# Two convolution layers in one kernel: the 1x1 input layer on row halves, conv preparations moved, conv matmuls shared out anew

## The chip, the cores and the metric

One NeuronCore of a Trainium2 chip. The metric is device time of the whole program in microseconds (us). The engines named here are PE (TensorE; PEld is its weight loading), DVE (VectorE), ACT (ScalarE), POOL (GpSimd) and SP (SyncE, which starts the DMAs). Each runs its own instructions in the order in which they were written and waits on semaphores of the others.

## The reference

```python
x = x + L0_conv(gn(x))   # x: 16 images, 32 channels, 96x96; 9x9 convolution, 32 to 32
x = x + L1_conv(gn(x))
# gn: group norm, 16 groups. L1_conv of an image:
x = conv2d(x, w_in, b_in)                    # 1x1, 32 to 64 channels: the input layer
f = rfft2(8x8 patches of x) * fft1
y = gelu(real and imaginary parts of f)
x = irfft2(complex(y) * fft2)                # back to 8x8 patches
x = gelu(depthwise 7x7 convolution(x) + b_dw)
x = conv2d(x, w_out, b_out)                  # 1x1, 64 to 32
```

## The kernel before, in words

A **pass** handles three images at once: the 9x9 convolution of image `it` (`conv_part`, L855), the spectral layer of image `it-1`, and the output layer of image `it-2`. There are 18 passes; in passes 2 to 14 all parts and the preparation of the next image are present. A pass is cut into 40 **steps** n, and each engine's program walks through the same 40 steps (`one_pass` of each engine). DVE and ACT (and SP) run the middle passes in a loop whose body is two passes, POOL in a loop of one pass; PE's passes are written out.

The convolution of an image is 12 **products** a = 0 to 11 (`ACCS`) of 27 matmuls each (L870), 324 in all, in two chunks of six products. `CONV_WEIGHT` (L79) and `CONV_TO` (L81) say how many of them PE issues in each step; `FINISH[a]` (L96) is the step in which product a is complete. Steps below 20 are walked one by one, and PE issues half of a step's conv matmuls before its other work and half behind. From step 20 on the steps go in **pairs** (`taken`, L89): in the even step n PE issues its conv matmuls, then forward(n), inverse(n), inverse(n+1), depthwise of both, forward(n+1), and the conv matmuls of step n+1 follow.

When a product is finished, DVE adds it into x1 (`add_product`, L687); after the last product of a chunk it also takes three statistics (L717). The data of product a+5 (`AHEAD`) is prepared at step `SPLIT[a]` (L99): a transform into `xt` by POOL (`transform` L398, for the first two products of a chunk) or DVE (L677), its high part by ACT (`split_high` L467), its low part by POOL (`split_low` L414). A new chunk needs more first: `normalise` (DVE, L653), `lean` (DVE, L668) and `mix_inner` (POOL, L388).

The spectral layer of group m (16 groups of 4 channels): forward transform on PE (`forward` L899, m = n-18), `scale_spectrum` on DVE (L719), `gelu_spectrum` on ACT (L497), `weigh` on POOL (L420), inverse transform on PE (`inverse` L913, m = n-20), copies into z by DVE (`to_z` L732) and ACT (`odd_to_z` L480), a DMA of side strips, depthwise matmuls on PE (`depthwise` L928, m = n-24), and `gelu_pixels` on ACT (L489). In a pair ACT runs gelu(n), both copies, both `gelu_pixels`, gelu(n+1); DVE runs add_product of the step ahead of scale(n), both copies, scale(n+1).

The input layer (L968) runs in steps 9 to 17, one unit a step: two matmuls of 128 rows (four image bands of 32 channels) against a block-diagonal table of 256 columns. Each float32 matmul appears as two records. DVE moves each unit's bank of 512 columns into `patches` (L757) and adds the bias. The four banks `two_ps` and `inv_ps` are used in turn, so a unit waits for the unit four before it. The output layer (`turn` L875, `turned_copy` L473, `project` L888, `add_out` L793) fills steps 0 to 9 and uses the same four banks. The first forward, in step 18, waits until all of `patches` is there.

```python
    return () if n % 2 else (n, n + 1)            # L93: pairs from step 20 on
    SPLIT.append(min(STEPS - 1, max([FINISH[_a] + (1 if (_a + AHEAD) % PARTS else 3), *SPLIT[-1:]])))  # L99
    mid = (hi, (lo + hi) // 2, hi)[len(steps)]    # L951: conv matmuls ahead of the step's other work
```

Of the kernel before, what the change touches and what calls it, by code (L numbers as in the profile page):

```python
# [19 lines left out]
ALU = mybir.AluOpType  # L20
# [51 lines left out]
WIN_STEP, DFT_STEP, IDFT_STEP, DW_STEP = 9, 18, 20, 24  # L72
# [6 lines left out]
CONV_WEIGHT = [20 if n == 0 else 3 if n < DFT_STEP else 16 if n < IDFT_STEP else 14 if n < DW_STEP  # L79
# [34 lines left out]
def build(nc, x, l0_weight, l0_bias, w_in, b_in, fft1, fft2, dw_taps, b_dw, w_out, b_out,  # L114
          c_dft, c_idft, c_ident, c_group, c_grid, out):
    ctx = ExitStack()
    with ctx:
# [17 lines left out]
        win = sb("win", [P, C2, BANDS])  # L135
# [69 lines left out]
        NWIN = BR * PAIRS // 2  # L205
# [18 lines left out]
        def win_units(n):  # L224

            return range(n - WIN_STEP, n - WIN_STEP + 1) if 0 <= n - WIN_STEP < NWIN else range(0)

# [22 lines left out]
        def new_chunks(it, n, conv, prep):  # L250

            return [(i, t // PARTS) for a in range(ACCS) if conv and FINISH[a] == n for i, t in target(it, a, prep) if t % PARTS == 0]

# [125 lines left out]
        def _(pool):  # L379
# [52 lines left out]
            def one_pass(it, conv, prep, spectral):  # L432
                last = it - 1
                for n in range(STEPS):
# [4 lines left out]
                    for i, s in new_chunks(it, n - 2, conv, prep):  # L439
                        mix_inner(i, s)  # L440
# [19 lines left out]
        def _(act):  # L460
# [84 lines left out]
            for q in range(BANDS):  # L545
                nc.scalar.activation(win[C * q:C * q + C, :, q], win_in[C * q:C * q + C, :], ACT.Copy).then_inc(win_laid, 1)
# [11 lines left out]
        def _(dve):  # L558
# [127 lines left out]

            def add_product(it, parity, a, half):  # L687
# [53 lines left out]
            def one_pass(it, parity, seen, conv, prep, spectral, output):  # L741
# [3 lines left out]
                for n in range(STEPS):  # L745
# [8 lines left out]
                    for w in (win_units(n) if spectral else ()):  # L754

                        dve.wait_ge(win_done, NWIN * last + w + 1)
                        v.tensor_tensor(patches[:, :, :].rearrange("p o (q t) -> p o q t", q=BANDS)[:, :, :, 2 * w:2 * w + 2],  # L757
                                        win_ps[w % 4][:, :].rearrange("p (t o q) -> p o q t", t=2, o=C2),
                                        bin_row[:, :].unsqueeze(2).unsqueeze(3).broadcast_to([P, C2, BANDS, 2]), ALU.add).then_inc(win_ready, 1)
# [86 lines left out]
        def _(pe):  # L846
# [99 lines left out]
            def one_pass(it, first, conv, prep, spectral, output):  # L946
                last = it - 1
                for n in range(STEPS):
# [9 lines left out]
                    for w in (win_units(n) if spectral else ()):  # L958

                        r = 2 * w // PAIRS  # L960
                        pe.wait_ge(xbn_ready, BR * last + r + 1)
                        if w >= 4:
                            pe.wait_ge(win_ready, NWIN * last + w - 3)
                        if w == 2 and output:
                            pe.wait_ge(out_ready, UNITS * last)
                        for t in (2 * w, 2 * w + 1):
                            j = t % PAIRS
                            done = mm(win_ps[w % 4][:, BANDS * C2 * (t % 2):BANDS * C2 * (t % 2 + 1)],  # L968
                                      xbn[:, r, 2 * j:2 * j + 2, :].rearrange("p a n -> p (a n)"),
# [113 lines left out]
```

## Time and profile before

| | us |
|---|---|
| median of 3 runs (lowest, highest) | 1812.28 (1811.53, 1813.46) |
| the profiled execution | 1815.23 |
| its span, first to last instruction | 1812.7 |
| PE busy in the span | 1673.6 (92%) |
| DVE / ACT / POOL busy | 1200.1 / 847.8 / 619.4 |

The span is divided in the rows below by stretches and engines. A time "at 786.64" is us from the start of the span. A row of a timeline has the start, the length from the start of its first to the end of its last instruction, engine, line, operation, count, and in brackets the idle time ahead of it and what ended it.

### The profile page before, as it was taken

What the parts mean: (1) busy time and instruction counts of PE and PEld (TensorE: products, weight loads), DVE (VectorE), ACT (ScalarE), POOL (GpSimd) and SP (SyncE); (2) the same over time, 40 slices, a digit from 0 to 9 for tenths busy, and PEclk for the clock granted to TensorE, in tenths of its full rate; (3) what the DMA queues carried; (4) which work ended last, traced back from release to release, by engine and by line L of the source; (5) the groups of instructions that cost most, each with busy time, mean ns of one, the idle gap of its engine ahead of it and who ended that gap; (6) DMA issues with size and microseconds to landing.
All of it is one profiled execution on the core that took longest, in us unless ns stands there. A gap on an engine that the chain in (4) does not pass through costs nothing.

```text
span 1812.7 us, 39586 instructions
## 1 busy us (share of the span) xinstructions
PE 1673.6 (92%) x14208; PEld 1449.2 (80%) x14208; DVE 1200.1 (66%) x2833; ACT 847.8 (47%) x1954; POOL 619.4 (34%) x683
## 2 busy tenths in 40 slices
PE   0499999999999999999999999999999999999986
PEld 0498888888888888888889788888978888888855
DVE  8848577584866758476684857668485765848472
ACT  1314536364353635535363544626354462645554
POOL 2334334142432414344242433424243342424130
PEclk9999999999999999999999999999999999999988
DMA  7121233323223332322334232233423333322232
GB/s 134 23 53 44 67 66 80 77 67 72 65 65 69 83 77 68 73 62 64 66 86 80 62 72 59 73 67 80 86 57 71 64 75 66 78 59 59 57 77 62
DMA packets 219803, 125.29 MB, mean 69 GB/s; under 512 B 118744, under 2 KB 217432, under 8 KB 217432
## 3 DMA queue, kind: packets, MB, share of 16 engines
q1 hardware_dynamic: 219608, 122.76, 31.1%
q8 instruction: 114, 1.87, 0.5%
q14 instruction: 81, 0.66, 0.1%
HBM read 23.59 MB, written 18.87 MB: 23 GB/s over the span
## 4 chain that ended last, share of the span: by engine, by line
PE 32%; issue 29%; POOL 18%; DVE 12%; ACT 4%; SPq 2%; DMA 2%; POOLq 1%; DVEq 0%; ACTq 0%
PE conv_ps L870 12%; POOL yg L424 11%; PE inv_ps L893 6%; PE dw_ps L941 4%; POOL x_lo L417 3%; PE two_ps L883 3%; DVE patches L757 3%; DVE st L649 2%; SPq L354 2%; PE two_ps L968 2%; ACT z L487 2%; DMA zside<-z 2%; PE inv_ps L968 1%; PE two_ps L910 1%; POOL xt L408 1%
## 5 line engine op out<-in xcount | busy, mean ns | idle before, releaser
L870 PE MATMUL conv_ps<-x_hi,taps_lo 128*128 128x288 f32 x1728 | 566.2, 328 | 0.0
L870 PE MATMUL conv_ps<-x_hi,taps_hi 128*128 128x288 f32 x1728 | 528.6, 306 | 23.0 <-DVE taps_lo L828 21.1
L870 PE MATMUL conv_ps<-x_lo,taps_hi 128*128 128x288 f32 x1728 | 529.0, 306 | 0.0
L424 POOL TENSOR_TENSOR yg<-yg,fft_col 80x576 f32<-80x576 f32 x256 | 292.6, 1143 | 487.7 <-ACT yg L501 487.7
L739 DVE COPY z<-inv_ps 64x288 f32<-64x288 f32 (+2 forms) x768 | 332.4, 433 | 58.5 <-PE inv_ps L923 38.8
L870 PEld LDWEIGHTS conv_ps<-x_hi,taps_hi 128*128 128x128 f32 x1728 | 327.8, 190 | 45.1 <-DVE taps_lo L828 21.2
L870 PEld LDWEIGHTS conv_ps<-x_lo,taps_hi 128*128 128x128 f32 x1728 | 327.8, 190 | 32.2 <-issue 31.4
L870 PEld LDWEIGHTS conv_ps<-x_hi,taps_lo 128*128 128x128 f32 x1728 | 327.4, 189 | 24.9 <-issue 19.1
L501 ACT ACTIVATE yg<-yg 80x576 f32<-80x576 f32 x256 | 175.2, 684 | 299.8 <-DVE yg L727 299.7
L487 ACT ACTIVATE z<-inv_ps 64x288 f32<-64x288 f32 (+2 forms) x768 | 302.0, 393 | 23.1 <-PE inv_ps L923 4.4
L417 POOL TENSOR_TENSOR x_lo<-xt,x_hi 128x288 fp32r<-128x288 f32 x192 | 153.4, 799 | 375.2 <-ACT x_hi L471 375.2
L727 DVE TENSOR_TENSOR yg<-two_ps,fft_col 80x288 f32<-80x288 f32 x512 | 209.1, 448 | 92.6 <-PE two_ps L910 90.0
L471 ACT ACTIVATE x_hi<-xt 128x288 fp32r<-128x288 f32 x192 | 84.7, 442 | 379.7 <-POOL xt L408 268.4
L941 PE MATMUL dw_ps<-z,dw 128*64 128x144 f32 x2048 | 218.9, 289 | 19.3 <-DMA zside<-z 10.9
L941 PE MATMUL dw_ps<-zside,dw 96*64 96x144 f32 x2048 | 217.4, 287 | 0.0
L910 PE MATMUL two_ps<-patches,dft 64*80 64x288 f32 x1024 | 184.3, 437 | 26.0 <-DVE patches L757 21.2
L494 ACT ACTIVATE pix<-dw_ps,bdw_col 128x144 f32<-128x144 f32 x512 | 156.9, 380 | 67.8 <-PE dw_ps L941 65.3
L923 PEld LDWEIGHTS inv_ps<-yg,idft 80*64 80x64 f32 x2048 | 118.0, 137 | 71.4 <-issue 36.0
L923 PE MATMUL inv_ps<-yg,idft 80*64 80x144 f32 x2048 | 163.9, 296 | 7.7 <-POOL yg L424 7.1
L798 DVE SCALAR_TENSOR_TENSOR xb<-inv_ps,bout_col,xb 128x256 f32<-128x256 f32 x144 | 69.7, 484 | 140.9 <-PE inv_ps L893 139.0
L941 PEld LDWEIGHTS dw_ps<-z,dw 128*64 128x64 f32 x2048 | 137.3, 137 | 27.4 <-DMA zside<-z 14.6
L893 PE MATMUL inv_ps<-yg,wout 128*128 128x256 f32 x576 | 150.7, 385 | 3.3 <-ACT yg L478 3.3
(107 smaller groups left out, 1752.7 us busy)
## 6 DMA issues: line engine op xcount, KB each, us to landing
zside<-z SPq DMA_DIRECT2D x768, 78.0 KB, 2.8
x<-in_x_dram SPq DMA_DIRECT2D x64, 288.0 KB, 5.9
xb<-x SPq DMA_DIRECT2D x256, 72.0 KB, 2.1
out_dram<-xb SPq DMA_DIRECT2D x64, 288.0 KB, 4.4
dw<-in_dw_taps_dram SPq DMA_DIRECT2D x4, 1024.0 KB, 15.2
wout<-in_w_out_dram SPq DMA_DIRECT2D x8, 4.0 KB, 2.0
zside<-in_c_grid_dram SPq DMA_DIRECT2D x1, 121.5 KB, 2.1
xb<-in_l_weight_dram SPq DMA_DIRECT2D x4, 12.0 KB, 1.7
```

The lines of the kernel that those rows point to most:

```text
L417: pool.tensor_tensor(x_lo[:, a % PARTS, :, PAD9:PAD9 + W], xt[:, a % 2, :, :], x_hi[:, a % PARTS, :, PAD9:PAD9 + W].bitcast(F32), ALU.subt ...
L424: pool.tensor_tensor(spectrum[0:NFR, m % YRING], spectrum[0:NFR, m % YRING], fft2_col[0:NFR, GC * m:GC * (m + 1)].unsqueeze(2).broadcast_t ...
L487: nc.scalar.activation(to, pixels, ACT.Copy).then_inc(z_odd, 1)
L494: nc.scalar.activation(pix[:, 2 * m + a, :], dw_ps[m % 2][:, NPATCH * a:NPATCH * (a + 1)], ACT.Gelu, bias=bdw_col[:, 2 * m + a:2 * m + a + ...
L501: nc.scalar.activation(spectrum[0:NFR, m % YRING], spectrum[0:NFR, m % YRING], ACT.Gelu).then_inc(gelu1, 1)
L727: v.tensor_tensor(spectrum[0:NFR, m % YRING].rearrange("f c (n p) -> f p c n", p=2)[:, p], two_ps[p][0:NFR, 0:GC * NPOS].rearrange("f (c n ...
L739: v.tensor_copy(to, pixels).then_inc(z_even, 1)
L870: done = mm(conv_ps[a % CONV_BANKS][:, 0:CN], taps[:, j, dx, :], data[:, j, :, dx:dx + W], start=(i == 0), stop=(i == MACS - 1))
L893: done = mm(inv_ps[u % 2][:, 0:UQ * PX], wout[:, c].rearrange("p q o -> p (q o)"), turned[:, u % 2, :, PX * c:PX * (c + 1)].rearrange("p e ...
L910: done = mm(two_ps[p][0:NFR, 0:GC * NPOS], dft[PX * p:PX * (p + 1), 0:NFR], data, start=True, stop=True)
L923: done = mm(inv_ps[m % 2][PX * c:PX * (c + 1), NPATCH * a:NPATCH * (a + 1)], idft[0:NFR, :], spectrum[0:NFR, m % YRING, 2 * a + c, :], sta ...
L941: done = mm(dw_ps[m % 2][PX * c:PX * (c + 1), NPATCH * a:NPATCH * (a + 1)], dw[0:rows, ch, side, :], data.rearrange("p (r c) -> p r c", c= ...
```

## The change

The input layer is done in three **trips**, in steps 10, 13 and 16. A trip covers six patch pairs with 12 matmuls of 64 rows and 128 columns, upper and lower row half in turn; it fills all four banks (384 of 512 columns each), and a trip waits until DVE has emptied all four banks of the trip before. DVE empties 12 banks of 384 columns instead of 9 of 512.

The conv weights of steps 1 to 9 go from 3 to 5 and of steps 10 to 17 from 3 to 6. Worked out from the formulas: 69 conv matmuls lie in steps 0 to 17 before, 98 after; steps 18 to 39 get 255 before, 226 after.

| | products 0 to 11 |
|---|---|
| FINISH before | 3, 12, 18, 20, 22, 24, 27, 30, 32, 35, 37, 39 |
| FINISH after | 3, 9, 14, 18, 20, 22, 25, 28, 31, 34, 37, 39 |
| SPLIT before | 4, 15, 19, 21, 23, 25, 28, 33, 33, 36, 38, 39 |
| SPLIT after | 4, 12, 15, 19, 21, 23, 27, 31, 33, 35, 39, 39 |

Chunks are normalised / leaned / mixed at steps 12/13/14 and 30/31/32 before, 9/10/11 and 29/29/31 after. From step 20 on every preparation is put into an odd step (`settled`), and DVE does it behind `add_product` of that step.

```diff
-WIN_STEP, DFT_STEP, IDFT_STEP, DW_STEP = 9, 18, 20, 24
+WIN_TRIPS = (10, 13, 16)
+WIN_POS = PAIRS // 2
+DFT_STEP, IDFT_STEP, DW_STEP = 18, 20, 24
-CONV_WEIGHT = [20 if n == 0 else 3 if n < DFT_STEP else 16 if n < IDFT_STEP else 14 if n < DW_STEP
+CONV_WEIGHT = [20 if n == 0 else 5 if n < 10 else 6 if n < DFT_STEP else 16 if n < IDFT_STEP else 14 if n < DW_STEP
+def settled(n):
+    return n if n < IDFT_STEP else n | 1
+NORMAL = {a: settled(FINISH[a]) for a in range(ACCS) if (a + AHEAD) % PARTS == 0}
+LEAN = {a: settled(FINISH[a] + 1) for a in NORMAL}
+MIX = {a: settled(LEAN[a] + 1) for a in NORMAL}
-    SPLIT.append(min(STEPS - 1, max([FINISH[_a] + (1 if (_a + AHEAD) % PARTS else 3), *SPLIT[-1:]])))
+    SPLIT.append(min(STEPS - 1, max([settled(FINISH[_a] + (3 if _a in NORMAL else 1)), *SPLIT[-1:]])))
...
-        NWIN = BR * PAIRS // 2
+        NWIN = 4 * len(WIN_TRIPS)
...
# POOL
-                    for i, s in new_chunks(it, n - 2, conv, prep):
+                    for i, s in new_chunks(MIX, it, n, conv, prep):
                         mix_inner(i, s)
...
# DVE
+                    for r in (win_trips(n) if spectral else ()):
+                        for bank in range(4):
+                            third, h = divmod(bank, 2)
+                            dve.wait_ge(win_done, NWIN * last + 4 * r + bank + 1)
+                            at = PAIRS * r + WIN_POS * third
+                            v.tensor_tensor(patches[:, :, :].rearrange("p o (q t) -> p o q t", q=BANDS)[:, :, 2 * h:2 * h + 2, at:at + WIN_POS],
+                                            win_ps[bank][:, 0:P * WIN_POS].rearrange("p (t o q) -> p o q t", t=WIN_POS, o=C2),
+                                            bin_row[:, :].unsqueeze(2).unsqueeze(3).broadcast_to([P, C2, 2, WIN_POS]), ALU.add).then_inc(win_ready, 1)
...
-                    for i, a in ahead(it, n, conv, prep):
-                        if a % PARTS >= POOL_PARTS:
-                            transform(i, a)
-                    for i, s in new_chunks(it, n - 1, conv, prep):
-                        lean(i, s)
+                    if n < IDFT_STEP:
+                        transforms(it, n, conv, prep)
+                        for i, s in new_chunks(LEAN, it, n, conv, prep):
+                            lean(i, s)
                     for a in (finished(n) if conv else ()):
                         add_product(it, parity, a, 0)
                         if n >= IDFT_STEP:
                             add_product(it, parity, a, 1)
-                    for i, s in new_chunks(it, n, conv, prep):
+                    if n >= IDFT_STEP:
+                        transforms(it, n, conv, prep)
+                    for i, s in new_chunks(NORMAL, it, n, conv, prep):
                         normalise(i, parity if i is it else 1 - parity, s)
+                    if n >= IDFT_STEP:
+                        for i, s in new_chunks(LEAN, it, n, conv, prep):
+                            lean(i, s)
...
# PE
+                    for r in (win_trips(n) if spectral else ()):
+                        pe.wait_ge(xbn_ready, BR * last + r + 1)
+                        if r:
+                            pe.wait_ge(win_ready, NWIN * last + 4 * r)
+                        elif output:
+                            pe.wait_ge(out_ready, UNITS * last)
+                        for third in range(2):
+                            for t in range(WIN_POS):
+                                j = WIN_POS * third + t
+                                for h in range(2):
+                                    rows = slice(PX * h, PX * (h + 1))
+                                    done = mm(win_ps[2 * third + h][:, P * t:P * (t + 1)],
+                                              xbn[rows, r, 2 * j:2 * j + 2, :].rearrange("p a n -> p (a n)"),
+                                              win[rows].rearrange("p o q -> p (o q)"), start=True, stop=True)
+                                    if t == WIN_POS - 1:
+                                        done.then_inc(win_done, 1)
```

## Rows read from the trace of the kernel before

**Rows 1.** The profile page: busy time of each engine, share of the span, instructions.
```profile
PE 1673.6 (92%) x14208; PEld 1449.2 (80%) x14208; DVE 1200.1 (66%) x2833; ACT 847.8 (47%) x1954; POOL 619.4 (34%) x683
```

**Rows 2.** Busy time by stretch: start:end, length, PE, PEld, DVE, ACT, POOL, clock.
```profile
772.50:786.60 14.10, 12.67 (x72) 11.46 (x71) 12.19 (x25) 0.44 (x1) 3.16 (x4) 1.00 0.36 84
```

**Rows 3.** Waits of PE, stretch 240 to 1740 (14 passes): total, times, longest.
```profile
PE two_ps L910 <- DVE patches L757: 19.8, 14, 1.5
PE dw_ps L941 <- ACT pix L494: 7.8, 13, 0.6
PE inv_ps L923 <- POOL yg L424: 6.1, 14, 0.4
PE inv_ps L893 <- ACT yg L478: 3.1, 14, 0.3
...
PE dw_ps L941 <- DMA zside<-z: 2.8, 6, 0.7
```

**Rows 4.** Timeline of PE: one unit of the input layer, and the second conv matmul behind.
```profile
773.80 1.03 PE L968 MATMUL two_ps<-win,zside 128*128 128x256 f32 x4
...
774.80 0.30 PE L870 MATMUL conv_ps<-x_hi,taps_hi 128*128 128x288 f32 x1
```

**Rows 5.** Timeline of PE: 14 conv matmuls (first and last shown), then one forward.
```profile
787.66 0.29 PE L870 MATMUL conv_ps<-x_lo,taps_hi 128*128 128x288 f32 x1
...
789.43 0.29 PE L870 MATMUL conv_ps<-x_hi,taps_lo 128*128 128x288 f32 x1
789.66 0.71 PE L910 MATMUL two_ps<-patches,dft 64*80 64x288 f32 x4
...
790.54 0.30 PE L870 MATMUL conv_ps<-x_lo,taps_hi 128*128 128x288 f32 x1
```

**Rows 6.** Timeline of DVE: the last eviction of the input layer.
```profile
785.90 0.68 DVE L757 TENSOR_TENSOR patches<-two_ps,bin_row 128x512 f32<-128x512 f32 x1
```

**Rows 7.** Timelines of PE, DVE and POOL: steps 22 to 24 (POOL's row is weigh(23)).
```profile
800.01 0.72 PE L910 MATMUL two_ps<-patches,dft 64*80 64x288 f32 x4
...
800.77 0.82 DVE L727 TENSOR_TENSOR yg<-two_ps,fft_col 80x288 f32<-80x288 f32 x2 [0.87 <-PE two_ps L910]
...
805.74 0.72 PE L910 MATMUL two_ps<-patches,dft 64*80 64x288 f32 x4
806.38 1.44 PE L923 MATMUL inv_ps<-yg,idft 80*64 80x144 f32 x16
...
805.91 1.14 POOL L424 TENSOR_TENSOR yg<-yg,fft_col 80x576 f32<-80x576 f32 x1 [2.38 <-ACT yg L501]
```

**Rows 8.** Timeline of DVE, step 24: add product 5, (statistics), then scale(24).
```profile
805.53 0.46 DVE L713 TENSOR_TENSOR x<-x,conv_ps 128x288 f32<-128x288 f32 x1
...
807.42 0.80 DVE L727 TENSOR_TENSOR yg<-two_ps,fft_col 80x288 f32<-80x288 f32 x2
```

**Rows 9.** Timelines of POOL, ACT and PE: weigh(31), transform, gelu(32), split, inverse(35).
```profile
835.03 1.14 POOL L424 TENSOR_TENSOR yg<-yg,fft_col 80x576 f32<-80x576 f32 x1 [3.15 <-ACT yg L501]
...
843.68 0.79 POOL L408 TENSOR_TENSOR xt<-mix 128x288 f32<-128x288 f32 x1
...
837.53 0.68 ACT L501 ACTIVATE yg<-yg 80x576 f32<-80x576 f32 x1 [2.58 <-DVE yg L727]
...
844.59 0.44 ACT L471 ACTIVATE x_hi<-xt 128x288 fp32r<-128x288 f32 x1 [2.08 <-POOL xt L408]
...
843.78 0.71 PE L923 MATMUL inv_ps<-yg,idft 80*64 80x144 f32 x8 [0.45 <-POOL yg L424]
```

**Rows 10.** Timelines of DVE, ACT and PE: the end of a pass and the next start.
```profile
754.30 1.48 DVE L717 BATCH_NORM_STATS2 st<-x 128x6 f32<-128x384 f32 x3
757.42 0.06 DVE L627 MEMSET gn<- 128x1 f32 x1 [1.64 <-issue]
...
755.55 0.60 ACT L478 ACTIVATE yg<-two_ps 128x512 f32<-128x512 f32 x1 [2.68 <-PE two_ps L883]
...
757.33 1.03 PE L893 MATMUL inv_ps<-yg,wout 128*128 128x256 f32 x4
```

More of the change, by code:

```diff
@@ L134, in build @@
         dw = sb("dw", [P, C2, 2, PX])
-        win = sb("win", [P, C2, BANDS])
+        win = sb("win", [P, C2, 2])
         bin_row = sb("bin_row", [P, C2])
@@ L222, in wait_xt, with win_trips @@
                 engine.wait_ge(xt_dve, DVE_PARTS * (CHUNKS * i + s) + j - POOL_PARTS + 1)
-        def win_units(n):
-            return range(n - WIN_STEP, n - WIN_STEP + 1) if 0 <= n - WIN_STEP < NWIN else range(0)
+        def win_trips(n):
+            return [r for r, step in enumerate(WIN_TRIPS) if step == n]
         def halo_parts(m, c):
@@ L248, in ahead, with new_chunks @@
             return [t for a in range(ACCS) if conv and SPLIT[a] == n for t in target(it, a, prep)]
-        def new_chunks(it, n, conv, prep):
-            return [(i, t // PARTS) for a in range(ACCS) if conv and FINISH[a] == n for i, t in target(it, a, prep) if t % PARTS == 0]
+        def new_chunks(steps, it, n, conv, prep):
+            return [(i, t // PARTS) for a in steps if conv and steps[a] == n for i, t in target(it, a, prep)]
         block = ctx.enter_context(nc.Block())
@@ L545, in _ @@
             for q in range(BANDS):
-                nc.scalar.activation(win[C * q:C * q + C, :, q], win_in[C * q:C * q + C, :], ACT.Copy).then_inc(win_laid, 1)
+                nc.scalar.activation(win[C * q:C * q + C, :, q % 2], win_in[C * q:C * q + C, :], ACT.Copy).then_inc(win_laid, 1)
             one_pass(0, 0, 0, True, True, False, False)
@@ L685, in transform, with transforms @@
                 v.scalar_tensor_tensor(xt[:, a % 2, :, :], left, scale, right, ALU.mult, ALU.add).then_inc(xt_dve, 1)
+            def transforms(it, n, conv, prep):
+                for i, a in ahead(it, n, conv, prep):
+                    if a % PARTS >= POOL_PARTS:
+                        transform(i, a)
             def add_product(it, parity, a, half):
@@ L753, in one_pass @@
                         group_norm(gn2, last, rstd2, norm2)
[L754 to L759, printed above, removed]
+                    for r in (win_trips(n) if spectral else ()):
[6 more added lines that the diff above has]
+                                            bin_row[:, :].unsqueeze(2).unsqueeze(3).broadcast_to([P, C2, 2, WIN_POS]), ALU.add).then_inc(win_ready, 1)
                     steps = taken(n, conv) if spectral else ()
@@ L957, in one_pass @@
                         project(it - 2, n - 1)
-                    for w in (win_units(n) if spectral else ()):
-                        r = 2 * w // PAIRS
+                    for r in (win_trips(n) if spectral else ()):
                         pe.wait_ge(xbn_ready, BR * last + r + 1)
-                        if w >= 4:
-                            pe.wait_ge(win_ready, NWIN * last + w - 3)
-                        if w == 2 and output:
+                        if r:
+                            pe.wait_ge(win_ready, NWIN * last + 4 * r)
+                        elif output:
                             pe.wait_ge(out_ready, UNITS * last)
[L966 to L969, printed above, removed]
-                                      win[:, :, :].rearrange("p o q -> p (o q)"), start=True, stop=True)
-                        done.then_inc(win_done, 1)
+                        for third in range(2):
[8 more added lines that the diff above has]
+                                        done.then_inc(win_done, 1)
                     if steps:
```

## The prediction, made before the changed kernel was run

> **What bounds the kernel now.** I read the page first: PE is busy for 92% of the span, DVE for 66% [rows 1]. A busy PE may still be waiting inside its modelled ends, so next I read the waits of PE over 14 steady passes [rows 3]. They are small, and each comes once a pass: 1.4 us for `patches` ahead of the first forward, then 0.56 for `gelu_pixels`, 0.44 for a weighing, 0.22 for the turned copy, 0.2 for a DMA. So a pass is PE's work and little else, and the change can gain in two ways only: less work on PE, or these waits. Every new wait of PE, in turn, is paid in full.
>
> The one stretch with a different limit is the input layer, from the last projection to the first forward, 772.5 to 786.6: DVE is busy for 12.19 of 14.10 us, PE for 12.67 [rows 2]. At its end PE waits for DVE.
>
> **The prices.** 13 conv matmuls start within 1.77 us, 0.136 each [rows 5]. A unit of the old input layer and one conv matmul take 774.80 less 773.80, 1.00 us; less the conv matmul that is 0.86 for four records, 0.216 for 256 columns [rows 4]. Nine units are 7.8 us a pass.
>
> A trip is 24 records of 128 columns. That upper and lower row halves run side by side is seen in the forward, which has the same form: from 789.43 to 790.54 are 1.11 us, less two conv matmuls 0.84 [rows 5]. At 0.216 per 256 columns, four records of 288 columns would take 0.97 one after the other, and 0.49 in twos, so they run in twos, and about 0.35 goes to the change from full to half rows and back. A trip is then 12 times 0.108 plus 0.35, 1.65 us, and three trips 4.9. The upper bound is halves that take turns: 24 times 0.108 plus 0.35, 2.95 a trip, 8.8 in all. I take 4.9, by the nearest row.
>
> A page of the Trainium skill speaks against this part: TensorE: Matmul & The Clock Gate, section LDWEIGHTS, has the load's time go with its columns and not its rows, about columns over 1.2 in ns, so that a half-high load of 128 columns costs as much as a full one, 107 ns as an estimate from that page. The change makes twice as many loads, and loads in turn would make a trip 2.9 us. The same page, in its part on row and column tiling, lets loads of different row groups overlap; the 0.71 us of the whole forward, with its four loads, is on that side.
>
> **The input stretch.** PE's work in it falls from 33 conv matmuls and nine units, 12.3 us, to 51 conv matmuls and three trips, 11.9. But DVE sets its end. Twelve evictions of 384 columns are as long as nine of 512 at 0.68 a piece [rows 6], 0 to 0.3 us more with the fixed part of each. Product 2, added in step 18 before, now finishes in step 14 and is added inside the stretch: four instructions of the size of product 5's addition, 0.46 each, 1.8 us at most [rows 8]. DVE's 12.19 becomes about 14, and all of it now queues behind the last addition of the output layer, since product 1's addition and the normalising come in step 9, ahead of the first trip's evictions. The 1.9 us in which DVE was idle are used up. So the first forward comes 14.1 us after the last projection, as today, and PE waits about 2 us in it instead of 1.4, spread over the third trip and the first forward. What is gained is the 18 conv matmuls done meanwhile, which steps elsewhere no longer do: 18 times 0.136, **-2.4 us a pass** (bounds -1.9 to -2.9). That the trips are cheap on PE gains nothing more; it makes the room.
>
> Waits added: the first trip waits for the last addition of the output layer, covered by five conv matmuls (0.7 us) against 0.5 of addition; the third waits for the evictions of the second, behind which DVE has three pairs of statistics.
>
> **Where the later steps lose.** Steps 18 to 39 have 29 conv matmuls fewer, and those covered the chain forward, scale, gelu, weigh, inverse.
>
> Steps 22 to 25. Today forward(22) starts at 800.01, scale(22) 0.76 later, weigh(23) ends at 807.05, and forward(24) starts at 805.74 [rows 7]. inverse(25), half a block of 16 records behind the 806.38 of inverse(24), is wanted at 806.9, so the weighing is already 0.2 late. After, two conv matmuls are gone (21 for 23), and inverse(25) is wanted 6.6 us behind forward(22). And product 5 now ends with the last matmul ahead of forward(22); today it ends three matmuls ahead of forward(24), and its addition and statistics take 807.42 less 805.53, 1.89 us, which hold scale(24) until 1.68 behind its forward [rows 8]. In step 22 that becomes 1.68 plus three times 0.136, 2.1 instead of 0.76: weigh(23) ends 1.3 later, 8.4 behind forward(22). PE waits 1.8, today 0.2: **+1.6**. Step 24 hides this today because its depthwise matmuls make the pair longer; step 22 has none.
>
> Steps 31 to 35. `mix_inner` and the transform of a new image's first product both fall in step 31 on POOL, behind weigh(31). The split on ACT waits for them, and gelu(32) is queued behind the split. By POOL's rows weigh(31) ends at 836.17; two mixes and a transform of the same shape at 0.79 and a split of 0.44 put gelu(32) 2.9 behind that, where it starts 1.36 behind it today (837.53) [rows 9]. The delay of 1.5 goes down the chain to weigh(33) and inverse(35), where PE waits today already (0.45 idle at 843.78). With two conv matmuls fewer, and the pair before a little shorter, **+1.65**. What ACT was held by today, two splits in step 33 (2.08 idle before the first [rows 9]), is then one: the waits for `gelu_pixels` and for the side strips, 0.56 and 0.2, go: **-0.76** (bounds 0 and -0.76).
>
> The end of a pass. Products 10 and 11 both have their preparation in step 39, behind the addition and statistics of product 11. The statistics end at 755.78; two transforms of the addition's size, 0.46 each, and a split at 0.44 keep ACT until 757.1, and then comes the turned copy of the next pass, 0.60, which runs at 755.55 today. The projection that reads it, at 757.33 today and 0.27 earlier with two conv matmuls fewer, waits **0.6** [rows 8 to 10]. Where a loop starts over (every second pass, five times), DVE shows 1.64 us of idle issue behind its last instruction [rows 10]. ACT has a loop of the same body; its cost is not shown, as it lies inside 2.68 us of idle [rows 10]. Bounds 0 and 2.68; I take DVE's 1.6, five times, **8 us** for the run.
>
> The turned copy's wait of 0.22 elsewhere goes with the longer steps 1 to 8: **-0.2**. SP issues the same DMAs; the relays behind product 5 move from step 24 to 22, ahead of side strips needed four steps later: 0.
>
> **The sum.** A steady pass: -2.4 + 1.6 + 1.65 - 0.76 + 0.6 - 0.2, +0.5; 14 of them, +7. Loop starts +8. The pass without preparation has no new image: -2.4 + 1.6 - 0.76 - 0.2, -1.8. The passes without conv or spectral work: 0. Together +13 on a span of 1812.7, which is the median of the runs (1812.3) within 0.5; the profiled execution's own time, 1815.2, has 2.5 around its span. Prediction 1826.
>
> **Rivals.** First, **faster**: the chains of steps 22 and 31 are not later than today. The point is where scale(22) starts: up to 1.0 behind its forward, and a gelu(32) within 1.5 of weigh(31), nothing new waits, and 14 times 3.25 plus 1.6 go from the sum: 1826 less 47, 1779; with one of the two, 1802. For it: one chain is late by only 0.2 and the other by 0.45 today, so little cover is missing, and keeping the preparations out of even steps frees DVE ahead of scales 28 and 30. Against it: the queues are in order, and the rows price both. Chance 0.3.
>
> Second, **row halves in turn**: the change does not do what it says. PE's work in the stretch is 6.9 plus 8.8, 15.7 us, 1.6 over today's 14.1, 15 times on top of the sum: 1850. Against it the forward's row. 0.07.
>
> Third, **no change**: -2.4 against new waits a little smaller than priced, or a loop start that costs ACT nothing (1818), 0.15.
>
> **How the numbers follow.** My forecast has 0.48; with the second rival slower has 0.55, same 0.15, faster 0.30. A measurement tells about 0.2%, 3.6 us, from no change. The range, 1780 to 1842, takes the forecast with its bounds, the third rival and nearly all of the first, and leaves out the second. The bounds are 7 us for the 18 matmuls, 11 for the waits that may stay, 8 for the loop starts; seldom all one way, together about 14, so the likeliest case alone reaches from 1812 to 1840.
>
> **What would show it.** PE waits: for `patches` (first forward and third trip together) near 2 us a pass; inverse on the weighing 3 to 4 us a pass, from 0.44, at steps 25 and 35; projection on the turned copy at the first projection of a pass, 0.6 or over 2. A trip of 12 pairs in 1.3 to 1.7 us. ACT idle for POOL's transform in step 31. Wrong if the inverse's waits stay under 1 us a pass, or if the first forward comes much under 14 us behind the last projection.

## The result, and the profile after

| | before | after |
|---|---|---|
| median of 5 runs (lowest, highest) | 1812.28 (1811.53, 1814.06) | 1845.08 (1837.14, 1846.37) |
| the profiled execution | 1815.23 | 1837.14 |
| its span | 1812.7 | 1834.9 |
| mean granted clock of TensorE in it | 0.990 | 0.984 |

The ratio is 1.0171 (95% interval 1.0149 to 1.0193): slower by 33 us where 13 were forecast, and outside the range. The profiled execution is the fastest of the five; the other four have spans of 1841.6 to 1844.0 with a mean clock of 0.978. That spread between runs of one kernel matters below.

The page of after, busy time (against [rows 1]): PE is busy for 21 us less and still ends later, so it waits longer.

```profile
PE 1652.7 (90%) x14784; PEld 1418.9 (77%) x14784; DVE 1195.8 (65%) x2881; ACT 849.3 (46%) x1954; POOL 619.8 (34%) x683
```

The waits of PE in after, stretch 240 to 1740 (total, times, longest; against [rows 3]):

```profile
PE inv_ps L944 <- POOL yg L434: 30.4, 41, 1.8
PE inv_ps L914 <- ACT yg L488: 19.2, 14, 3.3
PE two_ps L931 <- DVE yg L742: 15.1, 14, 1.1
PE two_ps L991 <- DVE patches L774: 11.6, 13, 0.9
PE two_ps L931 <- DVE patches L774: 5.1, 13, 0.4
```

The inverse on the weighing rose from 6.1 to 30.4, the projection on the turned copy from 3.1 to 19.2, and a wait is new: a forward on the scaling. The two `patches` lines together are 16.7, under the 19.8 of before; `gelu_pixels` and the side strips are gone from the list.

**The input stretch.** Timeline of PE in after: last projection, the last conv matmul ahead of a trip, the trip and the two conv matmuls behind it, the third trip, the first forward. Behind it the last projection in the timeline of PE in before, and the busy time in after of the 14.10 us that end at the first forward (columns as in [rows 2]).

```profile
666.96 1.03 PE L914 MATMUL inv_ps<-yg,wout 128*128 128x256 f32 x4
...
668.36 0.30 PE L891 MATMUL conv_ps<-x_lo,taps_hi 128*128 128x288 f32 x1
668.66 0.94 PE L991 MATMUL two_ps<-win,zside 64*128 64x128 f32 x12
669.40 0.87 PE L991 MATMUL inv_ps<-win,zside 64*128 64x128 f32 x12
670.20 0.40 PE L891 MATMUL conv_ps<-x_hi,taps_lo 128*128 128x288 f32 x1
670.43 0.30 PE L891 MATMUL conv_ps<-x_hi,taps_hi 128*128 128x288 f32 x1
...
677.31 0.94 PE L991 MATMUL two_ps<-win,zside 64*128 64x128 f32 x12 [0.89 <-DVE patches L774]
...
681.76 0.71 PE L931 MATMUL two_ps<-patches,dft 64*80 64x288 f32 x4 [0.38 <-DVE patches L774]
```

```profile
771.67 1.02 PE L893 MATMUL inv_ps<-yg,wout 128*128 128x256 f32 x4
```

```profile
667.62:681.72 14.10, 12.87 (x127) 11.65 (x125) 13.56 (x32) 0.89 (x2) 6.23 (x8) 1.00 0.36 85
```

A trip takes 1.54 us (668.66 to 670.20), so the row halves do run side by side. DVE has no idle time of note from 668.02 to 681.7: it is busy for 13.56 of 14.10 against 12.19 before. PE waits at the third trip and at the first forward, 0.89 and 0.38. From the start of the last projection to the first forward are 14.80 us; before, they were 14.97 (771.67 to 786.64; the 772.5 of [rows 2] is the first unit of the input layer, not the projection). In this stretch lie 51 conv matmuls instead of 33.

**Steps 22 to 25.** Timelines of PE and DVE in after (against [rows 7, 8]):

```profile
587.96 0.71 PE L931 MATMUL two_ps<-patches,dft 64*80 64x288 f32 x4
...
590.89 0.72 PE L931 MATMUL two_ps<-patches,dft 64*80 64x288 f32 x4 [1.09 <-DVE yg L742]
...
596.35 0.71 PE L944 MATMUL inv_ps<-yg,idft 80*64 80x144 f32 x8 [0.38 <-POOL yg L434]
...
588.15 0.45 DVE L728 TENSOR_TENSOR x<-x,conv_ps 128x288 f32<-128x288 f32 x1 [0.81 <-PE conv_ps L891]
588.64 1.48 DVE L732 BATCH_NORM_STATS2 st<-x 128x6 f32<-128x384 f32 x3
590.04 0.80 DVE L742 TENSOR_TENSOR yg<-two_ps,fft_col 80x288 f32<-80x288 f32 x2
```

The statistics of product 5 hold scale(22) until 2.08 behind its forward. PE pays twice: forward(23) cannot write before scale(22) has read the banks (1.09), and inverse(25) still comes too early (0.38).

**Steps 31 to 35.** Timelines of POOL, ACT and PE in after (against [rows 9]). The weighing of 949.00 is weigh(31), the `gelu` of 953.16 is gelu(32), the weighing of 958.19 is weigh(33), and the inverse of 959.39 is inverse(35).

```profile
949.00 1.14 POOL L434 TENSOR_TENSOR yg<-yg,fft_col 80x576 f32<-80x576 f32 x1 [3.15 <-ACT yg L511]
950.11 0.79 POOL L405 TENSOR_TENSOR mix<-xn 128x288 f32<-128x288 f32 x1
...
951.62 0.80 POOL L418 TENSOR_TENSOR xt<-mix 128x288 f32<-128x288 f32 x1
...
952.81 0.44 ACT L481 ACTIVATE x_hi<-xt 128x288 fp32r<-128x288 f32 x1 [3.88 <-POOL xt L418]
953.16 0.67 ACT L511 ACTIVATE yg<-yg 80x576 f32<-80x576 f32 x1
...
958.19 1.14 POOL L434 TENSOR_TENSOR yg<-yg,fft_col 80x576 f32<-80x576 f32 x1 [2.97 <-ACT yg L511]
...
959.39 0.71 PE L944 MATMUL inv_ps<-yg,idft 80*64 80x144 f32 x8 [1.82 <-POOL yg L434]
```

ACT waits 3.88 us for POOL's transform with gelu(32) queued behind it, and the delay arrives at inverse(35).

**The start of a pass** where the loops of DVE and ACT start over (against [rows 10]), timelines of DVE, ACT and PE in after:

```profile
980.06 0.06 DVE L637 MEMSET gn<- 128x1 f32 x1 [1.64 <-issue]
...
978.17 0.81 ACT L481 ACTIVATE x_hi<-xt 128x288 fp32r<-128x288 f32 x2 [3.42 <-DVE xt L695]
981.64 1.08 ACT L488 ACTIVATE yg<-two_ps 128x512 f32<-128x512 f32 x2 [2.65 <-issue]
...
982.29 1.13 PE L914 MATMUL inv_ps<-yg,wout 128*128 128x256 f32 x4 [3.15 <-ACT yg L488]
```

What before hid in 2.68 us of idle is now in the open: ACT needs 2.65 us here, a whole microsecond more than DVE, and with the late splits ahead of it PE waits 3.15. At the five loop starts ACT's issue takes 2.57 to 2.84 and PE waits 3.06 to 3.33. The longest issue, in the timeline of ACT:

```profile
760.52 1.08 ACT L488 ACTIVATE yg<-two_ps 128x512 f32<-128x512 f32 x2 [2.84 <-issue]
```

**The clock.** Windows of after (columns as above; the clock is the number ahead of the last two): behind such a wait at a pass start (one of 3.27 ended at 543.13), the stretch right after it, and behind the wait for weigh(33).

```profile
545.00:546.60 1.60, 1.60 (x10) 1.59 (x9) 0.00 (x0) 0.00 (x0) 0.00 (x0) 0.50 0.72 180
548.40:550.00 1.60, 1.60 (x12) 1.50 (x11) 0.55 (x5) 0.60 (x1) 0.00 (x0) 1.00 1.33 189
960.40:963.60 3.20, 3.20 (x29) 2.82 (x26) 1.53 (x4) 3.02 (x9) 2.28 (x3) 0.52 0.18 45
```

For some 3 us behind a long wait the engine runs at 1.2 instead of 2.4 GHz. One projection of four records, timeline of PE in after, at either level:

```profile
546.57 1.50 PE L914 MATMUL inv_ps<-yg,wout 128*128 128x256 f32 x4
...
548.91 1.03 PE L914 MATMUL inv_ps<-yg,wout 128*128 128x256 f32 x4
```

Between 137 and 1744 us the trace of before has no such stretch; after has nine there, four behind the wait at a pass start, five behind the wait for weigh(33).

**Where the 22 us of the profiled pair lie.** From first forward to first forward, read off the timelines of PE, a pass took 106.2 to 107.0 us before. After, five passes take 106.2 to 106.6; three take 108.1 or 108.2, with a half-clock stretch behind inverse(35), and the last of the 14 has one too (106.8 against 105.2 before); five take 111.2 to 111.5, where the loops start over. The 14 passes last 1520.3 us against 1490.2, 30 more: five times 4.9, about 24, from the passes with a loop start and 6 to 7 from the half-clock stretches of the four others; the passes without either are as long as before. The first forward comes 4.2 earlier (143.2 against 147.4), and what follows the 14 passes is 3.7 shorter.

**And the other four runs.** A mean clock m over a span S leaves 2(1 - m)S at the lower level, if there are just the two. For before that is 36 us (0.990), for the profiled run of after 59 (0.984), for its other runs 81 (0.978). So a usual run of after has 45 us more at half clock than before, and loses at most half of that, 22 us, by it; that would be most of the 33, and the 7 to 9 us between its own runs would fit too (22 us more at half clock, up to 11 lost). This is worked out from means, not seen in a trace, as only one run has one.

### The profile page after: what moved, and what is told of

Same layout as the page of the kernel before. It is cut to its first block, busy times and chain, and to the rows that moved or that the text cites. A ratio compares the mean times of both kernels' runs of the same rounds, so it can differ in the third digit from the quotient of the medians.

```text
span 1834.9 us, 40768 instructions
## 1 busy us (share of the span) xinstructions
PE 1652.7 (90%) x14784; PEld 1418.9 (77%) x14784; DVE 1195.8 (65%) x2881; ACT 849.3 (46%) x1954; POOL 619.8 (34%) x683
## 4 chain that ended last, share of the span: by engine, by line
PE 36%; issue 30%; POOL 17%; DVE 10%; ACT 4%; SPq 1%; DMA 1%; POOLq 1%; DVEq 0%; ACTq 0%
PE conv_ps L891 14%; POOL yg L434 10%; PE dw_ps L962 8%; PE inv_ps L914 7%; POOL x_lo L427 3%; PE two_ps L904 3%; PE inv_ps L944 2%; ACT z L497 2%; POOL xt L418 2%; DVE patches L774 1%; PE two_ps L931 1%; DVE x L720 1%; DVE st L732 1%; ACT pix L504 1%; SPq L364 1%
## 5 line engine op out<-in xcount | busy, mean ns | idle before, releaser
L891 PE MATMUL conv_ps<-x_hi,taps_hi 128*128 128x288 f32 x1728 | 537.8, 311 | 22.4 <-DVE taps_lo L849 21.1
L891 PE MATMUL conv_ps<-x_hi,taps_lo 128*128 128x288 f32 x1728 | 539.4, 312 | 0.0
L742 DVE TENSOR_TENSOR yg<-two_ps,fft_col 80x288 f32<-80x288 f32 x512 | 209.3, 449 | 104.6 <-PE two_ps L931 103.0
L944 PE MATMUL inv_ps<-yg,idft 80*64 80x144 f32 x2048 | 171.7, 299 | 35.1 <-POOL yg L434 33.6
L914 PE MATMUL inv_ps<-yg,wout 128*128 128x256 f32 x576 | 153.5, 390 | 19.6 <-ACT yg L488 19.6
```

The costliest lines, as they stand in the source:

```text
L742: v.tensor_tensor(spectrum[0:NFR, m % YRING].rearrange("f c (n p) -> f p c n", p=2)[:, p], two_ps[p][0:NFR, 0:GC * NPOS].rearrange("f (c n ...
L891: done = mm(conv_ps[a % CONV_BANKS][:, 0:CN], taps[:, j, dx, :], data[:, j, :, dx:dx + W], start=(i == 0), stop=(i == MACS - 1))
L914: done = mm(inv_ps[u % 2][:, 0:UQ * PX], wout[:, c].rearrange("p q o -> p (q o)"), turned[:, u % 2, :, PX * c:PX * (c + 1)].rearrange("p e ...
L944: done = mm(inv_ps[m % 2][PX * c:PX * (c + 1), NPATCH * a:NPATCH * (a + 1)], idft[0:NFR, :], spectrum[0:NFR, m % YRING, 2 * a + c, :], sta ...
```

## The experiments

In all of them the time is the median, and the ratio is to the kernel before, run on the same chip. Differences "to after" are between medians of batches on different chips; the kernel before was within 3 us (1812.3 to 1815.4) on all of them.

**1 to 4: undoing one late chain at a time.** The theory: three waits (steps 31 to 35, the end of a pass, step 22), each with its own cause in a queue. The rival: the halves or the shared-out matmuls cost the time, and removing the waits gives back little.

Mixes of a new chunk one step earlier, so that POOL has done them when weigh(31) comes:

```diff
-MIX = {a: settled(LEAN[a] + 1) for a in NORMAL}
+MIX = {a: LEAN[a] + 1 for a in NORMAL}
```

> One edit to the changed kernel: the mixes of a new image move from step 31 to step 30 on POOL, ahead of weigh(30), into idle time there. Theory (three new waits of PE, each paid in full, and a clock that falls to half after the longest of them): gelu(32) is no longer held, the wait of 1.7 to 2.0 us before inverse(35) goes, 14 times, about 25 us, and with it the 3.4 us stretches at half clock that follow it (5 in the profile, about 1.7 us each): 1845 less 25 to 33, 1812 to 1820. Rival (the late steps lack conv matmuls as cover, so a wait removed there comes back behind the next link): the wait moves to another inverse or to the depthwise matmuls of steps 36 and 38, under 8 us gained, 1837 to 1845.

Measured: 1807.78 (1804.12 to 1811.0), ratio 0.9964 (0.9949 to 0.9979), 37 below after. The wait of inverse(35) is gone; plain passes are 104.6 to 105.1 us. It gives more than the wait's 20 us, since the half-clock stretches behind it are gone as well (four are left, all at pass starts).

The last preparations in steps 38 and 39 instead of both in 39, and DVE's transform ahead of the addition there:

```diff
-... settled(FINISH[_a] + (3 if _a in NORMAL else 1)) ...
+... settled(FINISH[_a] + (3 if _a in NORMAL else 1)) if FINISH[_a] < 37 else FINISH[_a] + 1 ...
-                    if n < IDFT_STEP:
+                    if n < IDFT_STEP or n >= 38:
                         transforms(it, n, conv, prep)
```

> One edit to the changed kernel: the last two preparations of a pass go back to steps 38 and 39 and on DVE ahead of the addition and statistics of the last product. Theory: ACT reaches the end of its loop body before the pass ends, so neither the 0.55 us (9 passes) nor the 3.2 us (5 passes where the loop starts over, ACT idle 2.65 us for issue) is left before the first projection: 21 us, and the half-clock stretches at the start of passes (4 in the profile, 1.7 us each) go too: 1845 less 21 to 28, 1817 to 1824. Rival (the cost of a loop start is there wherever it falls, on PE's way by DVE or SP if not by ACT): under 8 us, 1837 or more.

Measured: 1805.03 (1803.59 to 1808.54), ratio 0.9944 (0.9926 to 0.9962), 40 below after, and far more than expected. The projection's wait falls from 19.2 to 0.2 in all, and passes with a loop start last 106.3 instead of 111.4 (one of the five 107.9, with a half-clock stretch behind the wait for weigh(33)). So ACT's 2.65 us at a loop start is harmless where the splits ahead of it are early.

Statistics of product 5 behind scale(23):

```diff
-                    for t in range(each * s, each * (s + 1)):
-                        v.bn_stats(...)
+                    if s:
+                        stats2(it, parity, a)
...
+                        if conv and PARTS - 1 in finished(n):
+                            stats2(it, parity, PARTS - 1)
```

> One edit to the changed kernel: the statistics behind product 5 move from ahead of scale(22) to behind scale(23) on DVE. Theory: scale(22) starts 0.8 to 1.3 us behind its forward instead of 2.1, the wait of forward(23) on it (1.1) and most of that of inverse(25) (0.5) go, 15 passes, 20 to 25 us; no half-clock stretch followed this wait, so their number stays: 1820 to 1825. Rival (cover by conv matmuls is what is missing in steps 22 to 25, not DVE's place): the wait stays at inverse(25), with under 8 us gained.

Measured: 1827.18 (1823.31 to 1834.49), ratio 1.0074 (1.0051 to 1.0098), 18 below after; expected were 20 to 25. The forward's wait for the scaling, 15.1 in 14 passes, has left the list; the trace has ten half-clock stretches, one of them twice as long as the others, where after has nine, which takes a little of the gain back. inverse(25) still waits (0.33 at 593.58 in its timeline, 0.38 in after), so that part has another cause, which no run tested alone; 0.2 that was there before and 0.27 of cover gone with two conv matmuls would explain it.

All three edits together:

> The three edits of the other runs together. Theory: the waits are at different places of the pass and add up: 25 + 21 + 22, and all half-clock stretches of the steady passes (8 to 14 of them, 1.7 us each): 1845 less 80 to 92, 1753 to 1765, faster than the kernel before by about 3%. Rival (missing cover): no more than 20 us together, 1825 or more.

Measured: 1764.87 (1761.84 to 1768.7), ratio 0.973 (0.9708 to 0.9753): faster than before by 49 us and than after by 80, and the fastest kernel of the study. The parts add up to 95, but edits 1 and 2 had each taken away half-clock stretches. Waits of PE in 4, 240 to 1740:

```profile
PE two_ps L999 <- DVE patches L779: 14.5, 15, 1.4
PE inv_ps L952 <- POOL yg L434: 10.8, 36, 0.6
PE two_ps L939 <- DVE patches L779: 6.5, 14, 1.3
PE dw_ps L970 <- DMA zside<-z: 4.6, 4, 3.2
...
PE inv_ps L922 <- ACT yg L488: 0.2, 1, 0.2
```

Passes are 103.4 to 104.2 us, and the trace has no half-clock stretch between 143 and 1688 us. What is left is DVE's stretch; the 3.2 us for a side strip come at 1734.85, behind the steady passes.

**5 and 9: one part of the change alone.** The kernel before with only the trips (the part of the diff at `win_trips`, old conv weights and old preparations):

> The kernel before with the input layer in three trips of row halves alone; conv weights and preparations as before. Theory (DVE sets the end of the input stretch, and a trip waits for all four banks): the first forward comes 0 to 0.5 us earlier in a pass although PE has 2.9 us less to do, 1804 to 1814. Rival (PE's work is what a pass is made of): 2 to 2.9 us less a pass, 1766 to 1782.

Measured: 1810.62 (1804.92 to 1815.28), ratio 0.998 (0.9968 to 0.9992), as expected: cheaper matmuls on PE only wait for DVE. The profiled run's clock is 0.980, with seven half-clock stretches behind the waits at the trips, so a part of what the trips save goes there. Waits of PE in 5, 240 to 1740:

```profile
PE two_ps L991 <- DVE patches L774: 34.0, 16, 2.4
```

The kernel before with only the new conv weights (old units, old rule for preparations):

```diff
-CONV_WEIGHT = [20 if n == 0 else 3 if n < DFT_STEP else ...
+CONV_WEIGHT = [20 if n == 0 else 5 if n < 10 else 6 if n < DFT_STEP else ...
```

> The kernel before with the new conv weights alone; input layer in nine units and preparations in their old places. Theory: products finish at the new steps, so product 5's statistics stand ahead of scale(22) (1.7 us), the normalising ahead of scale(28) (1.1 us) and the split of product 13 falls in step 32 ahead of gelu(32) (2.2 us), as in the run with trips and weights; half-clock stretches follow the longest wait in most passes (1.3 to 1.7 us each). Without trips PE has 14.7 us to do in the input stretch, more than DVE, so less of the 18 matmuls is won than with them: 10 to 25 us above the run with trips and weights (1837), 1845 to 1862. Rival (the trips are what made those kernels slow): below 1825.

Measured: 1856.81 (1854.22 to 1862.19), ratio 1.0235 (1.0218 to 1.0252), as expected. Waits of PE in 9, 240 to 1740:

```profile
PE inv_ps L923 <- POOL yg L424: 48.5, 54, 2.3
PE two_ps L910 <- DVE yg L727: 15.1, 14, 1.1
```

No wait for `patches` is left, and the late chains are all there. So moving the matmuls makes the chains late, with or without the trips, and the trips are worth 20 us only where matmuls have been moved beside them (9 against 7, below).

**6 and 7: the new places of the preparations.** The kernel before with only `settled`, the tables `NORMAL`, `LEAN`, `MIX` and the new order on DVE:

> The kernel before with the new places of the preparations alone (odd steps, behind the addition on DVE); input layer and conv weights as before. Theory: the end of a pass costs 0.55 us nine times and 3.2 us five times with half-clock stretches of 1.7 us behind some of them, 21 to 28 us; the mixes now stand ahead of the transforms of step 33 on POOL, which holds ACT's copies 1.6 us longer and so the depthwise matmuls of step 36, 0 to 1.6 us a pass: 1833 to 1862. Rival (the preparations are harmless, and it was the conv weights that made the loss): within 6 us of 1813.

Measured: 1883.0 (1877.2 to 1885.66), ratio 1.0376 (1.0358 to 1.0395), worse than expected. Waits of PE in 6, 240 to 1740:

```profile
PE dw_ps L958 <- ACT pix L502: 27.9, 13, 2.2
```

With the old `FINISH` the new rule puts splits where `gelu_pixels` queues behind them: in ACT's timeline a split waits 1.76 us for POOL's transform (at 760.23), and `gelu_pixels` comes behind it at 763.21. The profiled run's clock of 0.973 on a span of 1878.2 is 101 us at half clock, 65 more than before, so up to 33 of the 70 us are lost to it.

After with the old rule of preparations (`settled(n)` returns n, the old order on DVE), so trips and weights together:

> The changed kernel with the preparations put back into the places and order of the kernel before; trips and new conv weights stay. Theory: the end of a pass and gelu(32) are free again, as in the two runs that undid one each (40 and 37 us), the 1.7 us of steps 22 to 25 stay, and the normalising now stands ahead of scale(28), which may cost 0 to 1.5 us a pass: 1775 to 1805. Rival (the two gains overlap or come back elsewhere): 1805 to 1815.

Measured: 1837.35 (1836.11 to 1839.05), ratio 1.0129 (1.0113 to 1.0145); the forecast of 1775 to 1805 was wrong. I had taken the old rule for the old queue. With the new `FINISH` it puts a split into step 32 ahead of gelu(32). Timelines of ACT and PE in 7:

```profile
629.58 0.44 ACT L481 ACTIVATE x_hi<-xt 128x288 fp32r<-128x288 f32 x1 [1.74 <-POOL xt L418]
629.92 0.67 ACT L511 ACTIVATE yg<-yg 80x576 f32<-80x576 f32 x1
...
636.15 0.92 PE L944 MATMUL inv_ps<-yg,idft 80*64 80x144 f32 x8 [2.00 <-POOL yg L434]
636.85 0.70 PE L962 MATMUL dw_ps<-z,dw 128*64 128x144 f32 x4
637.33 0.70 PE L962 MATMUL dw_ps<-zside,dw 96*64 96x144 f32 x4
```

It is the same knot by another route: a split that waits for POOL, with a gelu behind it, a late inverse, and the depthwise blocks at half clock (0.48 apart; 0.24 at the full one). It ends the pass early and has no wait at pass starts, and is still only 8 us under after. So with these weights neither rule is good; experiment 4's is.

**8: row halves in turn.** After with the loops over t and h exchanged, meant to make upper and lower half run one after the other:

```diff
-                            for t in range(WIN_POS):
-                                j = WIN_POS * third + t
-                                for h in range(2):
+                            for h in range(2):
+                                for t in range(WIN_POS):
+                                    j = WIN_POS * third + t
```

> The changed kernel with the two loops of a trip exchanged, so that three matmuls of one row half follow one another before three of the other; the same 24 records. Forecast before the result: if side by side is what makes a trip short, a trip grows from about 1.65 to about 2.9 us, 3.9 us a pass, of which the waits for patches (1.2 us a pass now) hide a part: 15 to 40 us more than the changed kernel, 1860 to 1885. Rival (halves never ran side by side, or loads set the pace): no difference, 1840 to 1848.

Measured: 1846.2 (1839.42 to 1850.25), ratio 1.0176 (1.0154 to 1.0197), the same as after. It did not do what it was meant to. Timeline of PE in 8, one trip and the conv matmul behind it:

```profile
669.80 1.01 PE L991 MATMUL two_ps<-win,zside 64*128 64x128 f32 x10
...
671.63 0.40 PE L891 MATMUL conv_ps<-x_hi,taps_lo 128*128 128x288 f32 x1
```

A trip takes 1.83 us from its first record to the conv matmul behind, 0.29 more than 1.54, where 24 records one after another would take 2.6 (24 times 0.108): they still overlap. The 0.29 is paid out of the wait for `patches`, whose line at the trips falls from 11.6 to 3.7. So PE's price per trip has no effect here, and halves really in turn were not tried.

**10: ACT's loop written out**, so that ACT has no loop start, and nothing else is changed:

```diff
-            with act.Fori(0, B // 2 - 2) as pair:
+            for pair in range(B // 2 - 2):
```

> The changed kernel with ACT's loop written out, so that ACT never starts a loop over; nothing else. Theory (the 3.2 us at the start of every second pass is the 0.55 us of the late split plus ACT's 2.65 us of issue at the loop start): five waits of 3.2 us become 0.55 like the others, and the half-clock stretches behind them go, 13 to 20 us: 1825 to 1832. Rival (the late transforms hold ACT, the loop has no part): 1840 to 1848.

Measured: 1810.53 (1808.97 to 1813.33), ratio 0.9978 (0.9965 to 0.999), 35 below after, twice what was expected. The projection waits at most 0.3 us, and half-clock stretches go from nine to three. The five passes that had a loop start are 106.3 us (111.4 in after), or 107.9 to 108.0 in the two of them that have a half-clock stretch; together they give back 22 us, and the other nine of the 14 passes 7. As only ACT's loop was changed, ACT's loop start is shown to be the cause. The unprofiled runs have clocks of 0.985 to 0.990, not 0.978, which fits the rest of the 35. The wait for weigh(33) is 1.43 in nearly every pass (1.50 to 1.82 in after), and all three half-clock stretches come behind it. Wait of the projection in 10, 240 to 1740; one such wait in the timeline of PE; busy time and clock of the stretch behind it:

```profile
PE inv_ps L914 <- ACT yg L488: 4.1, 14, 0.3
```

```profile
734.36 0.71 PE L944 MATMUL inv_ps<-yg,idft 80*64 80x144 f32 x8 [1.43 <-POOL yg L434]
```

```profile
735.40:738.60 3.20, 3.20 (x29) 2.82 (x25) 1.51 (x4) 3.03 (x9) 2.25 (x3) 0.50 0.18 43
```

**11: DVE's statistics earlier**, on top of experiment 4, to clear the third trip (the variance and the norm that follow from them have steps counted from the same constant and move too):

```diff
-STATS_STEP = 13
+STATS_STEP = 9
```

> The run with the three edits, and in it the six statistics of the next image in steps 7 to 9 in place of 11 to 13, so that 3.3 us of DVE's work leave the input stretch for steps in which DVE waits for PE. Theory (DVE sets the end of that stretch): the waits for patches at the third trip (0.96) and at the first forward (0.45) go, 1.4 us a pass, 14 passes, and the pass follows PE: 1765 less 20, 1742 to 1750. Rival (the evictions wait for the trips themselves, not for DVE's other work): 1760 to 1768.

Measured: 1777.28 (1770.47 to 1777.85), ratio 0.9786 (0.977 to 0.9801), 12 slower than 4 where a gain of some 20 was expected. In the steady passes the wait only moved to the second trip (0.93), and the 14 passes together are 2.5 us shorter, which fits DVE as the bound of the whole stretch. And the first pass lost 9 us (first forward at 153.5, in 4 at 144.2). With an end that is 1.1 shorter, that makes the 5.6 us between the two profiled runs; the rest of the 12 lies in runs without a trace. Timelines of DVE and PE in 11, first pass:

```profile
136.57 2.86 DVE L659 BATCH_NORM_STATS2 st<-x 128x6 f32<-128x384 f32 x6 [7.99 <-DMA x<-in_x_dram]
...
143.44 1.65 PE L999 MATMUL two_ps<-win,zside 64*128 64x128 f32 x12 [9.88 <-DVE patches L779]
```

The statistics wait 7.99 us for the load of the next image; moved up, they stand ahead of evictions in DVE's queue, and PE waits 9.88.

## Why the prediction was wrong

**Its failed step is the loop start, and with it the clock.** "I take DVE's 1.6, five times, 8 us for the run": ACT's issue took 2.57 to 2.84, around the upper bound of 2.68 that the text had given, and the first projection waited 3.06 to 3.33 instead of 0.6 plus 1.6, one us more. Above that, a pass with a loop start is 4.9 us longer, though its wait is only 2.85 longer than the ordinary 0.38. In the sum PE comes out of a wait at the speed at which it went in, but each of these five passes has a half-clock stretch of some 1.7 us, four of them right behind the loop start and one behind the wait for weigh(33). The last 0.3 is a later inverse(35) in every second pass (1.8 instead of 1.5), which experiment 2 has too and which is no part of the loop start. So the five passes cost 24 us, where the forecast had 8. DVE's row was the nearest in kind, but the bound stood in ACT's own row, and ACT's body has other work in it.

**The clock had no term at all.** The waits of inverse(35) were priced nearly right and still cost more, as five of them were followed by 3 us at 1.2 GHz. Such a stretch costs 1.7 us here (a pass of 108.2 against 106.5), so the nine of the profiled run cost some 15, and a usual run, by its mean clock, up to 22. A sum of waits is too small where such stretches follow them, and here they followed single idle times from 1.43 us (experiment 10) to 3.33. The profile of before could not have shown it: its longest wait in the steady passes, 1.46 ahead of each first forward, was never followed by one.

**The input stretch.** Right: the halves side by side, DVE's stretch as the bound (experiments 5, 8 and 11), and the gain. With 18 conv matmuls more the stretch is 0.15 shorter than before, so a pass gains 2.4 us and a little more. The forecast's 14.1 counts from the first unit of the input layer and not, as it says, from the last projection; counted alike, the stretch is 14.80 against 14.97. Not quite right: a trip. In the forecast's own reckoning, from the conv matmul ahead (668.36) to the second one behind (670.43) less two at 0.136, it takes 1.80 and not 1.65, and PE waits 1.3 at third trip and first forward instead of 2. Two of the three pairs of statistics stand ahead of the second trip's evictions on DVE, not behind them: they run from 673.38, the evictions from 675.23. The rule on weight loads (the Trainium skill, TensorE: Matmul & The Clock Gate, LDWEIGHTS), by which, as an estimate, loads in turn would make a trip 2.9 us, does not decide here: a trip measured 1.80, on the side of the overlap of different row groups that the same page of the Trainium skill has in Part 3, on row and column tiling.

**Steps 22 to 25.** Forecast +1.6 with all of the wait at inverse(25); measured 1.09 at forward(23), which waits for scale(22), and 0.38 at inverse(25). The sum was about right, the place was not: I had followed the late scaling to the weighing and the inverse, and not to the forward behind it. Experiment 3 confirms the cause of the first, with 18 us, and leaves the second as it is.

**Steps 31 to 35.** gelu(32) was put 2.9 behind the end of weigh(31), and came at 3.0 (953.16 less 950.14); inverse(35) waits 1.50 to 1.82 and inverse(31) about 0.27, together some 1.5 more than before's 0.45, where 1.65 was forecast. The waits for `gelu_pixels` and side strips went. Experiment 1 confirms the cause.

**The end of a pass** without a loop start: 0.38 of idle in most passes, 0.6 forecast. **The sum of a plain pass**, +0.5, came out at about 0, half a microsecond made up of the small differences above: a usual pass without half clock or loop start is 106.2 to 106.6 against 106.2 to 107.0. Not in the sum was the gain ahead of the 14 passes and behind them, 8 us.

**The rivals.** "No change" fell with the loop start; it assumed that this might cost nothing, which experiment 10 made true: 1811, 7 under the 1818 that the text gave for it. "Faster" fell with the two chains, yet its price was good: 1779, less the 8 for loop starts and 14 times 0.6, is 1763, and experiment 4, which removes all three waits, stands at 0.973 of before, which is 1763 on 1812.3. That the two agree to the microsecond is luck in part: in the trace of 4 the 14 passes gave back 41 us where that price has 47, and 9 came from ahead of them and behind, for which it has 3. "Row halves in turn" fell by the trip's length.

**What stays open.** Why a wait of one length is followed by half clock in one pass and not in the next: inverse(35) waits in every pass, and five of 14 dropped; in experiment 10 three dropped behind waits of 1.43, and in before none behind 1.46. Why the clock of the unprofiled runs of after is 0.978, when the profiled one has 0.984, was not seen either.

## What to carry to other kernels

When matmuls are moved under a stretch that another engine bounds, the gain is only as good as the cover that remains where they came from: list every in-order queue there and ask which preparation now stands ahead of a late chain. Three small moves (a mix one step earlier, a split one step earlier, statistics behind the scaling) turned 1.7% slower into 2.7% faster. Price a single long wait of PE above its length, and read the cost of a loop start on the engine itself, not on its neighbour.

## What the runs showed of the hardware

- PE is 90% busy over the span of after and still fell to 1.2 GHz for some 3 us behind waits of 1.50 to 3.33 us, and in experiment 10 behind waits of 1.43, in some passes and not in others. The shorter waits in the steady passes of after, up to 1.1 us, were not followed by it, nor were the 14 waits of 1.46 in before. Experiment 4, with none above 1.0 in its steady passes, has no such stretch in them.
- A loop start of a body of two passes takes DVE 1.61 to 1.71 and ACT 2.57 to 2.84 us of issue in after, and writing ACT's out gained 35 us, though ACT is busy for 46% of the span.
- The 24 records of a trip, in 12 pairs of an upper and a lower row half, take 1.80 us with the gaps to the conv matmuls on both sides. At the forecast's 0.108 for a pair that leaves 0.5 for the change from full to half rows and back, as an estimate; the forward left 0.35. The Trainium skill (TensorEngine Tiling (Array Packing), Key Properties) has a change of tiling mode drain the engine; a rest of this size fits that, and no run measured it alone.
